# Macaron block on eight cores: recip, x loads, transposes and group order of the attention, and ten weight slots in the first feed-forward

### What does this kernel compute?

```python
x = x + 0.5 * ffn(layernorm(x), W_fc, W_proj)
x = x + attention(layernorm(x), W_q, b_q, W_k, b_k, W_v, b_v, W_o, b_o)
x = x + 0.5 * ffn(layernorm(x), W_fc, W_proj)

def attention(inputs, ...):              # 16 heads of 64, causal
    q = einsum('bsd,hde->bhse', inputs, W_q) + b_q
    k = einsum('bsd,hde->bhse', inputs, W_k) + b_k
    v = einsum('bsd,hde->bhse', inputs, W_v) + b_v
    scores = einsum('bhse,bhte->bhst', q, k) / sqrt(64)
    attn = softmax(where(causal, scores, -inf))
    return einsum('bhst,bhte->bshe', attn, v).reshape(...) @ W_o.T + b_o

def ffn(x, W_fc, W_proj):
    h = square(relu(einsum('bsd,fd->bsf', x, W_fc)))
    y = einsum('bsf,df->bsd', h, W_proj)
    # five steps: mem = 0.9*mem + y - [mem > 1]; spike = [mem > 1]
    return mean of the five spikes
```

### What does the change do?

- Slots of the first feed-forward's weight ring: ten in place of seven. The three new ones lie in space that is free from tile 2 on; the semaphores of both feed-forwards' rings become one set.
- First feed-forward, tile 1: VectorE makes the sums weights(3) and s5(1, 3) ahead of the layer norm of block 9 (stats0, apply0), which waits for that block's load. Of GpSimd's cast DMAs, the one at the end of each of tiles 2 to 5 moves to that tile's start.
- Attention: the transposing loads of tile 1 are issued after groups 2, 4, 6 and 8 instead of in one run behind the first three q/k weights. The first three x loads move to step 8 of tile 0. Later x loads come from a table: the norm's step + 5, or + 3 in tiles 0 and 4, at the head of the step; before it was + 5 at its foot.
- In tiles 0 and 4 the reciprocal comes three steps after its pair's last products instead of two.
- In windows 0 and 4 the order of groups is all q, then k, with the first n group after k3 and the o groups after k4 to k7. The squares go by the group's last q or k. A step with two products with the values now does them before the fill in one more case (turns_twice).

```diff
@@ -22,7 +22,7 @@
 NT = BL * TB
 NBLK = NT * 4
 TURNED = 2
-RING1 = 7
+RING1 = 10
 NE = 5
 LAG = 3
...
     o = [("o", 4 * t + j, hf, 8) for t in tiles for j in range(4) for hf in range(2)]
     if w + 1 < NT:
 
-        for p in range(8):
-            if p >= 5:
-                g += o[2 * p - 10:2 * p - 8]
-            g += [("q", p, 0, 8), ("k", p, 0, 8)]
-        g += o[6:8]
         n = [("n", c, 0, 2) for c in range(2)]
         v = [("v", j, hf, 8) for hf in range(2) for j in range(4)]
-        g += v[0:2] + [n[0]] + v[2:4] + [n[1]] + v[4:6] + [("t", 0, 0, 1), v[6], ("b", 0, 0, 1), v[7]]
+        if w % TB == 0:
+            g += [("q", p, 0, 8) for p in range(8)]
+            for p in range(8):
+                g += [("k", p, 0, 8)]
+                if p == 3:
+                    g += [n[0]]
+                if p >= 4:
+                    g += o[2 * p - 8:2 * p - 6]
+            g += v[0:3] + [n[1]] + v[3:5] + [("t", 0, 0, 1), v[5], v[6], ("b", 0, 0, 1), v[7]]
+        else:
+            for p in range(8):
+                if p >= 5:
+                    g += o[2 * p - 10:2 * p - 8]
+                g += [("q", p, 0, 8), ("k", p, 0, 8)]
+            g += o[6:8]
+            g += v[0:2] + [n[0]] + v[2:4] + [n[1]] + v[4:6] + [("t", 0, 0, 1), v[6], ("b", 0, 0, 1), v[7]]
         if w == 0:
             g += [("c", 0, 0, 8), ("c", 0, 1, 8)]
     else:
@@ -74,6 +84,7 @@
 
 
 QK_BEFORE, N_BEFORE, O_BEFORE = of_kind("qk"), of_kind("n"), of_kind("o")
+QK_ORDER = [(_g[1], _g[2]) for _g in GROUPS if _g[1] in "qk"]
 
 
 def steps_of(w):
...
-RECIP_AT = {min(_l + LAG + (4 if TILE_OF[min(_l + LAG, NSTEP - 1)] % TB else 2), NSTEP): _u for _u, _l in enumerate(LAST_OF)}
+RECIP_AT = {min(_l + LAG + (4 if TILE_OF[min(_l + LAG, NSTEP - 1)] % TB else 3), NSTEP): _u for _u, _l in enumerate(LAST_OF)}
...
+def squares_from(k):
+    w, _, c = GROUPS[k][:3]
+    if c == 0:
+        return END_OF[GNO[w, "q", 7, 0]] + 1
+    return max(END_OF[GNO[w, "k", 7, 0]], END_OF[GNO[w, "n", 0, 0]]) + 1
+
+def turns_twice(w, s, done):
+    n = 0
+    for k in range(G0[w], G0[w + 1]):
+        if done < n + GROUPS[k][4] and n < UPTO[w][s] and bank_of(k)[1] in ENDS[STEP0[w] + s]:
+            return True
+        n += GROUPS[k][4]
+    return False
...
-            if GROUPS[k][1] == "n" and END_OF[GNO[w, "q", 7, 0] if GROUPS[k][2] == 0 else k - 3] + 1 == n:
+            if GROUPS[k][1] == "n" and squares_from(k) == n:
+                span = max(1, min(4 if w % TB else 2, END_OF[k] - n))
                 for r in range(8):
-                    waiting.insert(r, (min(n + r // (2 if w % TB else 4), max(n, END_OF[k])), ("sq", k, r)))
+                    waiting.insert(r, (n + r * span // 8, ("sq", k, r)))
...
+X_AT = {_m: _n + (5 if TILE_OF[_n] % TB else 3) for _m, _n in NORM_AT.items()}
...
+            f1ring += [sb(tail, f"f1ring{i}", [128, 1024], BF16) for i in range(7, RING1)]
...
+    RING_OF = [(u - 56) % RING1 for u in range(32 * NT)]
...
             # ffn1_dve, tile i
+            if i == 1:
+                weights(3)
+                sums.s5(i, 3)
             if more:
                 stats0(b + 1)
                 apply0(b + 1)
-            if i == 1:
-                weights(3)
-            sums.s5(i, 3)
+            if i > 1:
+                sums.s5(i, 3)
...
             # att_first_loads
-        for t in range(2):
-            for i in range(2):
-                sp.wait_ge(xn1_out[i], 32 * (t + 1))
-            for j in range(4):
-                alnt_part(sp, t, j)
-            for s in (0, 1, 2) if t == 0 else ():
-                wqk_load(sp, s)
+        for i in range(2):
+            sp.wait_ge(xn1_out[i], 64)
+        for j in range(4):
+            alnt_part(sp, 0, j)
+        for s in range(3):
+            wqk_load(sp, s)
...
             # ffn1_pool
+                if k == 0 and 2 <= i < 6:
+                    g.wait_ge(f["m_psum"], 16 * (i - 1) + 4)
+                    cast(10 + i)
...
-                if k == 3 and 2 <= i < 6:
-                    cast(10 + i)
...
             # att_pe
-                late = len(steps) == 2 and UPTO[w][s] - done <= 8
+                late = len(steps) == 2 and UPTO[w][s] - done <= 8 and not turns_twice(w, s, done)
...
             # att_sp
         for i in range(G0[0]):
             after(i)
+            if i in (2, 4, 6, 8):
+                alnt_part(sp, 1, i // 2 - 1)
...
-        for n in range(3):
-            x_load(n)
...
+                if n == 8:
+                    for m in range(3):
+                        x_load(m)
+                for m in range(max(0, 4 * w - 8), 4 * w):
+                    if X_AT.get(m) == n:
+                        x_load(m + 3)
                 for k in ENDS[n - 1] if n else []:
                     after(k)
...
-                for m in range(max(0, 4 * w - 8), 4 * w):
-                    if NORM_AT.get(m) == n - 5:
-                        x_load(m + 3)
```

More of the change, by code:

```diff
@@ L312, in build_nc @@
     with ExitStack() as ph:
-        f1ring = [sb(ph, f"f1ring{i}", [128, 1024], BF16) for i in range(RING1)]
+        f1ring = [sb(ph, f"f1ring{i}", [128, 1024], BF16) for i in range(7)]
         f1l = sb(ph, "f1lnt", [128, 8 * TOK], BF16)
@@ L388, in ffn_sems @@
         f.update({n: sem(tag + n) for n in ("t_made", "s_made", "s_used", "s_placed", "m_psum", "m_copy", "m_read")})
-        f["ring_in"] = [sem(f"{tag}ring_in{s}") for s in range(RING1 if tag == "f1" else 4)]
         return f
     FS = [ffn_sems("f1"), ffn_sems("f3")]
+    ring_in = [sem(f"ring_in{s}") for s in range(RING1)]
+    RING_OF = [(u - 56) % RING1 for u in range(32 * NT)]
+    RING3 = [16 * RING_OF[64:].count(k) for k in range(4)]
     LS = [{n: sem(f"ln{k}{n}") for n in ("var", "rstd", "out")} for k in range(3)]
@@ L705, in ffn1_pe @@
                 elif i >= 2:
-                    pe.wait_ge(f["ring_in"][u % RING1], 16 * ((u - 64) // RING1 + 1))
+                    pe.wait_ge(ring_in[RING_OF[u]], 16 * ((u - 64) // RING1 + 1))
                 if 32 * i + fk >= 4:
@@ L712, in ffn1_pe @@
                 for dk in range(8):
-                    w = w1(fk, dk) if i < 2 else f1ring[u % RING1][:, cols(0, dk)]
+                    w = w1(fk, dk) if i < 2 else f1ring[RING_OF[u]][:, cols(0, dk)]
                     x = pe.matmul(PB[fk % 4], w, lnt1(i)[:, dk * TOK:(dk + 1) * TOK], start=dk == 0, stop=dk == 7)
@@ L983, in g1 @@
                 elif i and fk % 2 == 0:
-                    pe.wait_ge(f["ring_in"][u % 4], 16 * (u // 4 + 1))
+                    pe.wait_ge(ring_in[u % 4], RING3[u % 4] + 16 * (u // 4 + 1))
                 if 32 * i + fk >= 4:
@@ L1135, in wqk_load @@
     def wqk_load(sp, s):
-        src = d_wqb if s % 2 == 0 else d_wkb
-        sp.dma_start(out=awqk[s % 3][:], in_=src[(s % 16) // 2]).then_inc(wqk_in[s % 3], 16)
+        kind, p = QK_ORDER[s]
+        sp.dma_start(out=awqk[s % 3][:], in_=(d_wqb if kind == "q" else d_wkb)[p]).then_inc(wqk_in[s % 3], 16)
     def wbig_load(sp, s):
@@ L1187, in unit_load @@
             if u < 64 + RING1:
-                for m, n in enumerate((32, 32, 32, 16 * RING1 + 16)):
+                for m, n in enumerate((32, 32, 32, 128)):
                     sp.wait_ge(wf_back[m], n)
-            sp.dma_start(out=f1ring[u % RING1][:], in_=d_wfcb[u % 32]).then_inc(f["ring_in"][u % RING1], 16)
+            sp.dma_start(out=f1ring[RING_OF[u]][:], in_=d_wfcb[u % 32]).then_inc(ring_in[RING_OF[u]], 16)
         for i in range(1, NT):
@@ L1822, in att_sp @@
         for m in range(NBLK - 12, NBLK - 4):
-            if NORM_AT.get(m, NSTEP) + 5 >= NSTEP:
+            if X_AT.get(m, NSTEP) >= NSTEP:
                 x_load(m + 3)
@@ L1861, in ffn3_sp @@
                 sp.dma_start(out=c3(f3["wfc"][u % 4 // 2], 4)[:, 2 * (u % 2):2 * (u % 2) + 2, :],
-                             in_=d_wfcb[c:c + 2].rearrange("a p n -> p a n")).then_inc(f["ring_in"][u % 4], 16)
+                             in_=d_wfcb[c:c + 2].rearrange("a p n -> p a n")).then_inc(ring_in[u % 4], 16)
     with top, nc.Block() as block:
```

### What does the profiler show before the change?

How to read it: one execution, slowest core, us unless ns; L and a number is a source line. 1 busy time by engine, 2 the same in 40 slices (tenths; PEclk the granted TensorE clock), 3 DMA queues, 4 the chain that set the end, 5 groups by cost and what they waited for, 6 DMA issues and landing times.

```text
span 2753.2 us, 47118 instructions; the slowest of 8 cores (2723.7 to 2753.2 us)
## 1 busy us (share of the span) xinstructions
PE 2624.5 (95%) x15328; PEld 1138.5 (41%) x15328; DVE 1533.2 (56%) x2278; ACT 1300.0 (47%) x1891; POOL 407.1 (15%) x615
## 2 busy tenths in 40 slices
PE   6998999999999899999997999899999999999998
PEld 3443444444444343333333333333444444444443
DVE  2088566575574646675755565574346346346344
ACT  5252452542632245577873468895242342442440
POOL 2120110110110033322222332221000000000000
PEclk9999999999999999999999999999999999999999
DMA  9995674765755554635255462334743443543741
GB/s 176 182 286 129 191 195 129 204 178 129 218 150 152 180 127 129 173 112 143 88 164 147 141 180 63 111 124 173 212 146 97 148 153 90 155 153 93 205 146 39
DMA packets 244075, 413.87 MB, mean 150 GB/s; under 512 B 113968, under 2 KB 118096, under 8 KB 236672
## 3 DMA queue, kind: packets, MB, share of 16 engines
q1 hardware_dynamic: 201200, 276.90, 34.6%
q0 software_dynamic: 42640, 133.95, 18.5%
HBM read 328.46 MB, written 92.54 MB: 153 GB/s over the span
## 4 chain that ended last, share of the span: by engine, by line
PE 78%; DMA 13%; DVE 4%; issue 2%; ACT 1%; POOL 1%; SPq 0%; DVEq 0%; ACTq 0%; POOLq 0%
PE pw L473 22%; PE pw L991 15%; PE pw L1337 12%; PE pw L714 11%; PE pw L1426 5%; PE pw L1454 5%; DMA f1ring<-wfcb 2%; PE pw L1040 2%; PE pw L1012 2%; DMA f1wpr<-wpr 2%; DMA f1t<-wfc 2%; PE pw L1335 1%; ACT ae L1548 1%; DMA aden<-au 1%; DMA den<-arcp 1%
## 5 line engine op out<-in xcount | busy, mean ns | idle before, releaser
L1548 ACT ACTIVATE ae<-pw,anegc 128x1024 bf16<-128x1024 f32 (+1 forms) x576 | 595.3, 1066 | 291.8 <-PE pw L1426 164.7
L991 PE MATMUL pw<-f3lnt,f3wfc 128*128 128x512 bf16 x2048 | 444.5, 379 | 0.0
L714 PE MATMUL pw<-f1lnt,f1ring 128*128 128x512 bf16 x1648 | 362.1, 381 | 11.6 <-DMA f1ring<-wfcb 11.2
L1062 ACT ACTIVATE f3r<-pw 128x512 f32<-128x512 f32 x256 | 152.8, 597 | 358.4 <-PE pw L991 357.9
L991 PEld LDWEIGHTS pw<-f3lnt,f3wfc 128*128 128x128 bf16 x2048 | 200.3, 98 | 241.6 <-issue 0.2
L743 ACT ACTIVATE f1r<-pw 128x512 f32<-128x512 f32 x256 | 152.9, 597 | 295.2 <-PE pw L714 290.6
L1337 PE MATMUL pw<-alnt,awqk 128*64 128x512 bf16 x1792 | 241.2, 387 | 15.6 <-DVE aq L1615 11.2
L714 PEld LDWEIGHTS pw<-f1lnt,f1ring 128*128 128x128 bf16 x1648 | 161.3, 98 | 210.7 <-issue 20.8
L1426 PE MATMUL pw<-aq,ak 64*128 64x512 bf16 (+3 forms) x1280 | 218.3, 355 | 11.8 <-ACT ae L1548 9.4
L1454 PE MATMUL pw<-ae,av 128*64 128x512 bf16 (+3 forms) x1280 | 215.1, 366 | 0.2 <-ACT ae L1548 0.2
L1668 DVE TENSOR_TENSOR aes<-ae 128x1024 bf16<-128x1024 bf16 x192 | 141.6, 738 | 111.0 <-ACT ae L1548 110.0
(11 more groups left out here) (164 smaller groups left out, 3370.1 us busy)
## 6 DMA issues: line engine op xcount, KB each, us to landing
f3wfc<-wfcb SPq DMA_DIRECT2D x112, 512.0 KB, 4.3
f1ring<-wfcb SPq DMA_DIRECT2D x192, 256.0 KB, 5.8
x<-f1xr POOLq DMA_DIRECT2D x32, 512.0 KB, 6.4
awqk<-wqb SPq DMA_DIRECT2D x64, 256.0 KB, 2.9
awqk<-wkb SPq DMA_DIRECT2D x64, 256.0 KB, 2.8
awb<-wvb SPq DMA_DIRECT2D x16, 1024.0 KB, 7.0
ax<-x SPq DMA_DIRECT2D x32, 512.0 KB, 4.9
arb<-den POOLq DMA_DIRECT2D x128, 128.0 KB, 3.4
```

The source lines that it names most:

```text
L714: x = pe.matmul(PB[fk % 4], w, lnt1(i)[:, dk * TOK:(dk + 1) * TOK], start=dk == 0, stop=dk == 7)
L991: x = pe.matmul(PB[fk % 4], w, t["lnt"][:, dk * TOK:(dk + 1) * TOK], start=dk == 0, stop=dk == 7)
L1062: a.activation(t["r"][n % 2][:], PB[fk % 4], AF.Relu).then_inc(f["h_relu"], 1)
L1548: a.activation(c3(ae[n % NE], 2)[:, :, u0:512], c3(PW[n % 2], 2)[:, :, u0:512], AF.Exp, bias=a_negc[w % 2][:, p:p + 1], scale=0.125).then_ ...
```

### What were the times without the change?

| quantity | value |
|---|---|
| median of 3 runs | 2752.39 us (2748.51 to 2762.63) |
| the profiled execution's own time | 2754.75 us |
| span of the profiled core, the slowest | 2753.2 us (all cores: 2723.7 to 2753.2) |
| TensorE matmul busy | 2624.5 us, 95% |
| VectorE / ScalarE / GpSimd busy | 56% / 47% / 15% |
| chain that ended last | PE 78%, DMA 13%, DVE 4%, issue 2% |
| PE idle by window: 900 to 950, 950 to 1000, 1000 to 1050 us | 8.5, 5.3, 10.3 us |
| PE idle by window: 1450 to 1500, 1500 to 1550, 1600 to 1650 us | 15.4, 8.8, 5.1 us |
| L1335 (q, k ahead of tile 0) waiting for awqk loads | 3.4 (wqb) and 2.6 us (wkb) |
| L1395 (groups n) waiting for squares, VectorE L1574 | 8.2 us in 7 waits |

### What was expected?

It took TensorE, with matmuls busy 95% of the span, as the bound; terms of 10 + 7 + 5 + 7 + 3 + 2 = 34 us, 28 kept, gave 2752 - 28 = 2724 us, between 2704 and 2748.

### What happened to the run time?

About level: a run takes 0.28% less time than it did.

| | before | changed |
|---|---|---|
| median of the runs | 2757.28 us (11 runs) | 2745.27 us (11 runs) |
| ratio of undisturbed runs | | 0.9972, 95% interval 0.996 to 0.9984 |
| the profiled execution's own time | 2754.75 us | 2745.48 us |
| span of the slowest core in it | 2753.2 us | 2743.9 us (core 5) |
| TensorE matmul busy | 2624.5 us, 95% | 2625.8 us, 96% |

A forecast was written before the change was run, and what follows sets the result against it.

The forecast's parts named there:

- the ring: First feed-forward: three more slots cover the longest of five ring waits totalling 11.2 us; 10 us back.
- the x load: Attention, tile 4: one load held TensorE 14.3 us; issued two steps earlier and ahead of the transposes, 7 us back.
- The reciprocal: Attention, tiles 0 and 4: a step later, VectorE waits less and its aq copies come earlier; 3 us back net.
- The transposes: Entry of the attention: transposes ahead of q/k weights make them late; spreading returns about 5 of 10 us.
- The earlier sums in the first feed-forward: First feed-forward: sums ahead of the layer norm remove TensorE's 8.0 us wait for late f1s; 7 us back.
- the strongest way to a slower kernel: Tiles 0 and 4: later reciprocal costs 16 pairs 3 us each, about 2769 us; slower by over 0.5%: chance 0.06.
- the order of groups: Attention, tiles 0 and 4: the new order returns 2 of TensorE's 8.2 us of waits for the squares.
- The allowance of 6 us: Whole kernel: some gain returns as waits elsewhere when moved transfers collide, so 28 of 34 us are kept.

### Why the prediction missed

The prediction was faster by 28 us; measured were 7.7 (ratio 0.9972, 0.996 to 0.9984). The direction held, and so did the ring and the x load; two terms had the wrong sign. The main cause of the small gain: two parts of the change cost time instead of saving it. The reciprocal a step later costs 9 to 14 us and the spread transposes 3 to 8 (the least by the time of the slowest core, the most by the stage's own length), and together, at about 17 us, they take back most of what the rest wins. With both put back the three runs had a mean of 2726.7 us, where the changed kernel had 2744.5 and the kernel before, run beside them, 2756.3; with the reciprocal alone put back it was 2735.9, with the transposes alone 2741.5.

- **The ring of ten slots, forecast at 10 us: right.** TensorE's waits for the ring had a mean of 9.8 us on the eight cores and went to none. The granted clock adds to it: on core 7, the slowest before, it was 0.83 and 0.84 of full in two stretches of 10 us in or behind such waits (410 to 420 and 630 to 640 us), and in the changed kernel it is 1.00 there. With only the first feed-forward's part of the change that stage went from a mean of 888.3 to 874.2 us.
- **The earlier sums in the first feed-forward, forecast at 7 us: much too large.** The 8.0 us were read from the core with the longest wait; the others had 1.8 to 6.1, the mean was 4.6. And the wait mostly moved on: TensorE now waits for the next sums (s1), which still stand behind the layer norm and its load, for a mean of 3.4 us. The term was worth about 1 us of waits. The stage as a whole still won 14 to 15 us, near the 17 of both terms, which is in part luck: idle time gives 11, and most of the rest is the clock, which the sum did not have.
- **The transposes, forecast at +5 us gained: wrong in sign.** The step that failed took the q/k weights to be late because of the transposes in front of them. On the slowest core these had been issued by 863 us, TensorE was busy without a gap until the first weights were needed at 896, and the DMA engines had a busy share of 0.05 from 885 to 900 us. (Of the 10 us that the term was taken from, the 4.1 us lie in tile 0's attention, after 950 us, and not at the entry.) Spread, the transposes came into the stretch where TensorE asks for a new 256 KB weight every 1.7 us: one such load took 15.12 us, the waits for these weights grew from a mean of 5.6 to 12.0 us and the entry (first q product to first scores) from 54.4 to 62.3, and with only the transposes put back they fell to 5.4 and 55.0.
- **The reciprocal, forecast at +3 us net: wrong in sign; this is the largest miss.** The prediction named this very wait as the strongest way to a slower kernel, at 3 us for each of 16 pairs, but gave its own sum a gain. What it priced was the wait that it saw (aq, 11.2 us), not the loop that the new place closes. The reciprocal now stands behind the next pair's copies, which wait for GpSimd's product, which waits for two DMAs behind the previous reciprocal: rounds of 13.0 to 16.3 us in tile 4. VectorE's waits for that product went from under 1 to 44 to 53 us on every core, and TensorE waited a mean of 10.7 us for late masks. With the reciprocal alone put back these waits were gone and the attention fell from a mean of 931.8 to 917.7 us. At 14 us the cost is 0.9 us for each of the 16 pairs, a third of the rival's price. The reason is seen in the pace of the pairs: in tile 0 GpSimd's products, one for each pair, were 10.58 us apart before and 10.33 with the reciprocal put back, and 11.43 us apart in the changed kernel. The loop costs only what it takes beyond the pace that the pairs have anyway.
- **The x loads and the order of groups, forecast at 7 + 2 us: the sum about right, the parts not.** With both losses put back the attention took 920.5 us, with only the feed-forward's part 928.7. The mean wait for ax went from 12.3 to 6.4 us in the changed kernel, and that for the squares from 9.0 to 1.9, much more than 2. But the waits for av, the copies of the value projections, went from 13.3 to 24.6 us, and stayed at 24.5 with the reciprocal put back. This third loss the sum had at nothing. Which part of the attention's other edits (the order of the groups, the x loads, the products with the values ahead of the fill) brings it was not tried.
- **The allowance of 6 us for waits that return elsewhere: far too small.** The two wrong signs alone took back about 17 us where 8 had been counted as gained.

### What carries over to other kernels?

Before an instruction is moved later on an in-order engine, follow its result all the way round: if it comes back to the same engine ahead of the next such instruction, the move closes a loop, and the price is what its round takes beyond the time that the work between two such instructions takes anyway, not the wait that vanished. Before a transfer is moved off a "crowded" place, look at who waits in the stretch that it leaves and in the one that it enters; here it left a stretch in which TensorE waited for nothing, for one in which TensorE needs a new weight every 1.7 us. And read a term of the sum from several cores, since the slowest core tends to be the one with the long waits: 8.0 us for the sums there, 4.6 in the mean.

### What did the runs show of the hardware?

A write of 4 KB to HBM (den, issued by GpSimd) took 1.74 us at its shortest and 7.05 at its longest on the chain within tile 0 of the changed kernel; the median of the eight there was 2.0 us. One lies in each round of the loop, and behind it the loads that spread it (arb, two of 128 KB, median 3.5 us). The Trainium skill, DMA: Bandwidth & Descriptors, section "Anatomy of one DMA — SWDGE (gpsimd) path", puts the fixed part of such a DMA at about 2.0 us, most of it the receipt from the target memory, and says that it can be long where the target is HBM; the median agrees with that, and what made the longest more than three times as long no run here isolates.

A transposing load of 128 x 1024 bf16 held SyncE's queue for 1.2 to 2.1 us in the changed kernel's entry, where a plain load of the same 256 KB held it for 0.32 to 0.51 us. With such transposes among the loads the DMA engines of core 7 were at a busy share of 0.99 and moved 162 GB/s (885 to 900 us); without them, in the kernel before, they moved the same 162 GB/s at a share of 0.58 (900 to 915 us).
